# Moving DMA issues between three engines' queues in a fused linear-attention and FFN kernel

## What was changed

The load of a weight copy moves from SyncE's program to ScalarE's, in every tile; it stands there behind the copies and silus of the chunk whose projection frees the slot. In state tiles the next loads of x move from SyncE to GpSimd, whose queue of DMAs has semaphores of its own for them, and the second pair of x's transposes comes one chunk earlier. v has three buffers instead of two.

```diff
     def xsem(self, m):
-        return (f"x{self.xhome(m)}", 16 * len(self.xprev(m)) + 16)
+        n = len([i for i in self.xprev(m) if self.x_by_pool(i) == self.x_by_pool(m)])
+        if self.x_by_pool(m):
+            return (f"xp{self.xhome(m) // 2}", 32 * n + 32)
+        return (f"x{self.xhome(m)}", 16 * n + 16)
...
-    vp = [sb(f"s_v{i}", [128, TT]) for i in range(2)]
+    vp = [sb(f"s_v{i}", [128, TT]) for i in range(3)]
...
+        def weights(u, cc):                      # ScalarE
+            i = p.wpos[(u, cc)] + NW
+            if i >= len(p.uses) or p.wfirst[i]:
+                return
+            sl, nxt = i % NW, p.uses[i][1]
+            act.wait_ge(sem("pe_proj"), i - NW + 1)
+            if p.wkept[i]:
+                act.wait_ge(sem(f"wkeep{sl}"), p.wkept[i])
+            act.wait_ge(sem(p.wscr[nxt][0]), p.wscr[nxt][1])
+            act.dma_start(out=wr[sl], in_=wscr[nxt]).then_inc(sem(f"wload{sl}"), 16)
...
         def silu_v(u, j):
-            if a >= 2:
-                act.wait_ge(sem(f"vturn{(a - 2) % NR}"), 16 * ((a - 2) // NR + 1))
-            act.activation(out=vp[a % 2], in_=pR[p.bank[("conv", u, V_ + j)]],
+            if a >= 3:
+                act.wait_ge(sem(f"vturn{(a - 3) % NR}"), 16 * ((a - 3) // NR + 1))
+            act.activation(out=vp[a % 3], in_=pR[p.bank[("conv", u, V_ + j)]],
...
                 pre_copy(u, V_ + 3)              # state tile; the other pairs alike
+                weights(u, V_ + 2)
+                weights(u, V_ + 3)
...
                 pre_copy(u, Q_ + a)              # own tile
+                weights(u, V_ + a)
+                weights(u, Q_ + a)
...
             silu_z(u, a)
+                weights(u, Z_ + a)
...
+        def x_load(m):                           # GpSimd
+            pool.wait_ge(sem("v_norm"), p.xprev(m)[-1] + 1)
+            pool.dma_start(out=xhomes[p.xhome(m)], in_=xrow(m)).then_inc(sem(p.xsem(m)[0]), 16)
...
                     w_load(u, V_ + i)
+                    if i in (2, 4):
+                        x_load(p.xnext(4 * u + 2 + i))
+                        x_load(p.xnext(4 * u + 3 + i))
...
         def weights(u, cc):                      # SyncE: keeps the storing of copies only
             if i + 2 < len(p.uses) and p.wfirst[i + 2]:
                 w_keep(i + 2)
-            i += NW
...
-            sp.dma_start(out=wr[sl], in_=wscr[nxt]).then_inc(sem(f"wload{sl}"), 16)
...
-                    if i in (1, 4):
-                        x_turn(m + (0 if i == 1 else 2))
-                        x_turn(m + (1 if i == 1 else 3))
+                    if i in (1, 3):
+                        x_turn(m + i - 1, False)
+                        x_turn(m + i, False)
```

More of the change, by code:

```diff
@@ L191, in lnprev, with x_by_pool @@
         return [i for i in range(m) if self.lnhome(i) == self.lnhome(m)]
+    def x_by_pool(self, m):
+        return self.npre > 0 and 8 <= m < 4 * self.npre + 6
     def xsem(self, m):
-        return (f"x{self.xhome(m)}", 16 * len(self.xprev(m)) + 16)
+        n = len([i for i in self.xprev(m) if self.x_by_pool(i) == self.x_by_pool(m)])
+        if self.x_by_pool(m):
+            return (f"xp{self.xhome(m) // 2}", 32 * n + 32)
+        return (f"x{self.xhome(m)}", 16 * n + 16)
     def turned(self, m):
@@ L938, in scalar_program @@
             pre_copy(u, K_ + 1)
+            weights(u, K_)
+            weights(u, K_ + 1)
             if late is not None:
@@ L946, in scalar_program @@
             pre_copy(u, K_ + 3)
+            weights(u, K_ + 2)
+            weights(u, K_ + 3)
             silu_k(u, 2)
@@ L951, in scalar_program @@
             pre_copy(u, K_ + 5)
+            weights(u, K_ + 4)
+            weights(u, K_ + 5)
             if u == 0:
@@ L960, in scalar_program @@
             pre_copy(u, K_ + 7)
+            weights(u, K_ + 6)
+            weights(u, K_ + 7)
             if u == 0:
@@ L969, in scalar_program @@
                 pre_copy(u, V_ + 1)
+                weights(u, V_)
+                weights(u, V_ + 1)
                 if u == 0:
@@ L981, in scalar_program @@
                 pre_copy(u, V_ + 5)
+                weights(u, V_ + 4)
+                weights(u, V_ + 5)
                 silu_v(u, 4)
@@ L984, in scalar_program @@
                 pre_copy(u, V_ + 7)
+                weights(u, V_ + 6)
+                weights(u, V_ + 7)
                 silu_v(u, 6)
@@ L1005, in scalar_program @@
                 silu_z(u, a)
+                weights(u, Z_ + a)
                 silu_q(u, a)
                 pre_copy(u, Q_ + b)
+                weights(u, V_ + b)
+                weights(u, Q_ + b)
                 if u == 0 and k == 0:
@@ L1015, in scalar_program @@
                 silu_z(u, b)
+                weights(u, Z_ + b)
                 silu_q(u, b)
@@ L1643, in wout_load @@
                 const("c_bias", biasb, d_bias.broadcast_to([128, 1024]))
+        def x_load(m):
+            if m >= 4 * NT:
+                return
+            pool.wait_ge(sem("v_norm"), p.xprev(m)[-1] + 1)
+            pool.dma_start(out=xhomes[p.xhome(m)], in_=xrow(m)).then_inc(sem(p.xsem(m)[0]), 16)
         const("c_bones32", bones32.rearrange("p a b -> p (a b)"), d_bones32)
@@ L1766, in w_keep, with x_turn @@
             sp.dma_start(out=wscr[p.uses[i][1]], in_=wr[i % NW]).then_inc(sem(f"wkeep{i % NW}"), 16)
-        def x_turn(m):
+        def x_turn(m, load=True):
             if m >= 4 * NT:
@@ L1778, in x_turn @@
                                    in_=lnhomes[p.lnhome(m)]).then_inc(sem(p.turned(m)[0]), 16)
-            x_load(p.xnext(m))
+            if load:
+                x_load(p.xnext(m))
         def k_turn(u, i):
@@ L1796, in v_turn @@
                     sp.wait_ge(sem("pe_state"), a - NR + 1)
-            sp.dma_start_transpose(out=vt[a % NR], in_=vp[a % 2]).then_inc(sem(f"vturn{a % NR}"), 16)
+            sp.dma_start_transpose(out=vt[a % NR], in_=vp[a % 3]).then_inc(sem(f"vturn{a % NR}"), 16)
         def xr_load(u, c):
```

## The program it belongs to

```python
x = x + attn(layernorm(x), W_qkv, conv_w, W_z, W_b, W_a, dt_bias, A_log, W_out)
x = x + ffn(layernorm(x), G1_R, G2_R, G1_I, G2_I, bias_real, bias_imag)   # x: 4 x 4096 x 1024, f32

def attn(x, ...):                        # D = 1024, H = 16 heads of 64
    mixed = silu(causal_conv4(x @ W_qkv.T))          # 3072 channels, 4 taps each
    q, k, v = split(mixed)               # heads; q and k are l2-normed, q * 64 ** -0.5
    z, beta = x @ W_z.T, sigmoid(x @ W_b.T)
    g = -exp(A_log) * softplus(x @ W_a.T + dt_bias)
    S = 0
    for t in range(4096):
        S = S * exp(g[t]) + outer(k[t], v[t] * beta[t])
        o[t] = q[t] @ S
    return (o * rsqrt(mean(o * o) + 1e-6) * silu(z)) @ W_out.T

def ffn(x, ...):                         # complex linear layer; W_real, W_imag unfolded from G1, G2
    return concat(xr @ W_real.T - xi @ W_imag.T + br, xr @ W_imag.T + xi @ W_real.T + bi)
```

## Where the time went without the edit

| what | before |
|---|---|
| time, median of 3 runs | 803.61 us |
| the profiled execution's own time | 801.38 us |
| its span, on core 3 | 799.7 us |
| spans of the odd cores (state and own tiles) | 795.6 to 799.7 us |
| spans of the even cores (own tiles alone) | 761.2 to 765.9 us |
| TensorE busy, core 3 | 667.1 us (83%) |
| ScalarE busy, core 3 | 359.1 us (45%) |
| share of the span in the chain that ended last: TensorE / DMA / ScalarE / SyncE's queue / VectorE | 49 / 11 / 10 / 10 / 8% |
| issue of one weight copy on SyncE's queue, median (least, most) | 326 (319, 1289) ns, 144 of them |
| the same, from issue to landing, median | 3.5 us |

### Its profile

The page is one execution under the profiler, slowest core; times in us unless marked ns, Lnnn a source line. Parts: engine busy times, 40 slices in busy tenths (PEclk is TensorE's granted clock), DMA queues, the critical chain, the costliest instruction groups (busy, mean ns, idle before and its releaser), DMA issues.

```text
span 799.7 us, 16647 instructions; the slowest of 8 cores (761.2 to 799.7 us)
## 1 busy us (share of the span) xinstructions
PE 667.1 (83%) x4562; PEld 301.2 (38%) x4562; DVE 408.3 (51%) x871; ACT 359.1 (45%) x566; POOL 116.7 (15%) x198
## 2 busy tenths in 40 slices
PE   0699689789798798279989889997998999997566
PEld 0344334334243333034444434443444444443222
DVE  3477146046055155024576555578656356854375
ACT  1454165155164164035565567255446725654210
POOL 3110000000000001003333331133023112220000
PEclk9999999899899899589999999999999999999779
DMA  6999955955955959997999738275653925256014
GB/s 152 256 147 192 248 141 126 208 133 123 224 149 135 205 137 140 151 156 138 212 215 185 192 96 223 73 145 122 151 162 114 208 68 134 36 139 198 2 27 131
DMA packets 157425, 119.87 MB, mean 150 GB/s; under 512 B 120076, under 2 KB 121374, under 8 KB 157328
## 3 DMA queue, kind: packets, MB, share of 16 engines
q1 hardware_dynamic: 146384, 103.19, 55.7%
q0 software_dynamic: 10944, 15.53, 13.4%
HBM read 87.51 MB, written 15.32 MB: 129 GB/s over the span
## 4 chain that ended last, share of the span: by engine, by line
PE 49%; DMA 11%; ACT 10%; issue 10%; SPq 10%; DVE 8%; DVEq 1%; ACTq 0%
PE pRG L400 21%; PE pRG L414 10%; DMA s_vt<-s_v 6%; PE pRG L579 5%; PE pRG L546 5%; SPq L1777 4%; DMA s_kt<-s_k 3%; SPq L1797 2%; DMA s_lnxT<-s_ln 2%; ACT L817 2%; SPq L1747 1%; ACT s_v L817 1%; PE pO L498 1%; PE pA L463 1%; SPq L1786 1%
## 5 line engine op out<-in xcount | busy, mean ns | idle before, releaser
L400 PE MATMUL pRG<-s_lnxT,s_w 128*128 128x512 bf16 x1408 | 345.1, 390 | 2.6 <-ACT s_v L817 2.2
L400 PEld LDWEIGHTS pRG<-s_lnxT,s_w 128*128 128x128 bf16 x1408 | 131.0, 100 | 156.6 <-issue 19.4
L414 PE MATMUL pRG<-s_pre,s_diag 128*128 128x512 bf16 x608 | 159.9, 386 | 23.0 <-DVE s_pre L1116 14.2
L1116 DVE CAST s_pre<-pRG 128x512 bf16<-128x512 f32 x76 | 52.6, 692 | 152.7 <-PE pRG L400 152.2
L817 ACT ACTIVATE s_v<-pRG 128x512 bf16<-128x512 f32 x64 | 37.8, 597 | 124.8 <-DMA s_vt<-s_v 101.5
L414 PEld LDWEIGHTS pRG<-s_pre,s_diag 128*128 128x128 bf16 x608 | 56.6, 100 | 92.7 <-issue 36.6
L795 ACT CAST s_pre<-pRG 128x512 bf16<-128x512 f32 x76 | 44.3, 583 | 76.9 <-PE pRG L400 76.9
L1224 DVE TENSOR_TENSOR s_kt<-s_kt,s_ekT 128x512 bf16<-128x512 bf16 x64 | 41.6, 685 | 53.7 <-DMA s_kt<-s_k 52.8
L498 PE MATMUL pO<-s_vt,s_kt 128*64 128x64 bf16 x512 | 20.9, 205 | 42.4 <-DMA s_vt<-s_v 36.4
L805 ACT ACTIVATE s_k<-pRG 128x512 bf16<-128x512 f32 x64 | 38.2, 596 | 31.2 <-PE pRG L414 28.4
L1621 POOL TENSOR_SCALAR_AFFINE_SELECT s_dsb<-s_dsb 128x1024 bf16<-128x1024 bf16 x24 | 27.8, 1157 | 162.8 <-ACT s_dsb L890 162.8
(11 more groups left out here) (131 smaller groups left out, 738.3 us busy)
## 6 DMA issues: line engine op xcount, KB each, us to landing
s_w<-wscr SPq DMA_DIRECT2D x144, 256.0 KB, 3.5
s_x<-x SPq DMA_DIRECT2D x24, 512.0 KB, 6.1
s_xa<-x SPq DMA_DIRECT2D x20, 512.0 KB, 5.5
s_w<-wcat POOLq DMA_DIRECT2D x32, 256.0 KB, 7.6
wscr<-s_w SPq DMA_DIRECT2D x32, 256.0 KB, 7.9
y<-s_x SPq DMA_DIRECT2D x12, 512.0 KB, 2.9
s_eb<-escr POOLq DMA_DIRECT2D x12, 256.0 KB, 6.8
s_wout<-woutd POOLq DMA_DIRECT2D x8, 256.0 KB, 6.2
```

The costliest lines, as they stand in the source:

```text
L400: ins = pe.matmul(ps, wr[i % NW][:, chunk(dc)], lnxT[u % 2][:, dc, :], start=(dc == 0), stop=(dc == 7))
L414: ins = pe.matmul(ps, dg[:, cc, chunk(tap)], pre[:, i % NB, tap:tap + 512], start=(tap == 0), stop=(tap == 3))
L1116: dve.tensor_copy(out=pre[:, i % NB, 3:515], in_=pR[p.bank[(u, cc)]]).then_inc(sem("v_pre"), 1)
```

## A guess before measuring

Odd cores set the end through state-tile waits: 799.7 us less 30 gives about 770; even cores 765.9 + 6 = 772, plus 4 us by which the median exceeds the longest span, gives 776 us, between 763 and 800.

## Measured

New time over old: 1.0145, so slower.

The change makes the kernel slower: 814.61 us (median of 4 runs, 812.15 to 819.88) against 803.61 us before, a ratio of 1.0145 with a 95% interval of 1.0075 to 1.0215. The forecast was 776 us, between 763 and 800. The profiled execution took 819.88 us. Some executions of every kernel fall into a slower state, in which the cores of one die run at a lower clock, so the time of a kernel is here the median of its other executions, and the ratios compare these alone.

The account below looks back on a forecast made before the run.

Parts of the forecast that it names:

- The third buffer of v: State tiles, odd cores: silu of v runs one buffer further ahead; with the issues leaving SyncE, 30 us back in all.
- Taking the weight loads out of SyncE's order: State tiles: transposes stand behind weight and x issues and waits; removing these, with the buffer, gives 30 us in all.
- x's loads on GpSimd: State tiles: x issues leave SyncE's order along with the weights'; no size of its own within the 30 us.
- ScalarE's extra work: Own tiles: some 33 issues of 0.33 us, 11 us a tile, mostly in idle time; even cores allowed 6 us.
- way to the other side: Even cores: every issue delays a silu or copy TensorE waits for, all 55 us paid, 825 us; slower had chance 0.12.

## Review

### Why the prediction was wrong

The forecast was 776 us, faster, and the kernel took 814.6 us against 803.6 before. It had two reasons for a gain, and one of them held. Times from different chips are compared here by their ratios to the kernel before on the same chip.

**The third buffer of v: right.** It was said that silu of v waits on the transposes because only two buffers stand between them, 101.5 us in all, and that one more buffer, together with the step below, would give about 30 us back on the odd cores, which set the end. With the third buffer alone the kernel took 781.0 us, 0.9725 of before (0.9693 to 0.9758), and the state tiles were done 22.5 us earlier (326.0 against 348.5 us, mean of the odd cores). The mechanism is shown, and it alone brings most of the 30 us.

**Taking the weight loads out of SyncE's order: the step that failed.** The prediction said that the transposes stand behind the weight issues and their waits in SyncE's one order, and that taking these out would speed the transposes up. It gave the move a price only in ScalarE's time for the issues, and none for what the loads do to the transposes once they are in a queue of their own. An issue of a weight load cost SyncE 0.33 us, and putting all weight loads back on SyncE while the rest of the change stayed gave 779.7 us, much the same as the buffer alone: no loss from that order is seen. What the move did was to put 256 KB a load into a second queue, whose transfers run on the same DMA engines beside the transposes. **This is the main cause of the slowdown: with the weights on ScalarE and the buffer, and nothing else changed, the kernel took 804.2 us (0.9972 of before), 20 us more than with the buffer alone, and in the whole change the move costs 35 us (814.6 against 779.7 us, 1.0145 against 0.9704 of before).** That the loss needs the bytes in that queue, and not ScalarE's issues and waits alone, is shown by the change with weight loads of an eighth of the bytes in state tiles: 782.7 us (0.9743), with every issue and wait of ScalarE in place. The same narrow loads on SyncE gave 773.2 us (0.9684), so with few bytes the choice of engine is worth some 5 us, with intervals that overlap, and with all bytes 35. In the trace the delay sits in the transposes: in the second to fourth state tile of the odd cores the first pair of x's transposes took a median of 12.0 us to land after the change, 6.7 with the weights back on SyncE, 5.7 with the weights on ScalarE but x's loads on SyncE, and 4.5 with the buffer alone; and TensorE's wait for the transposes of v, behind them in SyncE's queue, came to 32.5 us there instead of 17.3, 17.1 and 14.4.

The Trainium skill, page "DMA: Bandwidth & Descriptors", section "Queues, rings and completion order", says that each DMA engine takes turns between the queues that have work for it, a packet at a time; the landing times above agree with a queue of transposes that gets its turn later the more queues are busy. The same page, section "Issuing engines are not separate DMA queues", says that issuing from several engines saves only the time of the issue; here the three queues together filled 84% of the engines' time with the change and 85% with the weights back, so this agrees too, but the kernel's time differed by 35 us, of which the section says nothing. Packets of the single engines were not looked at, so that the turns as such are argued and not shown.

**x's loads on GpSimd.** They were part of the same step. With the weights on SyncE they cost nothing (779.7 us with them, 781.0 without), with the weights on ScalarE they cost some 14 us by the ratios (814.6 us with them, 799.2 with x's loads back on SyncE): a third busy queue hurts where a second is already there.

**ScalarE's extra work: about as forecast in the own tiles.** The prediction allowed the even cores 6 us for the issues in own tiles; they lost 2 to 5 us in the profiled executions. Its way to the other side, that every issue delays ScalarE by 11 us a tile, 55 in all, would have put the even cores at the end at 825 us; they stayed at 763 to 774 us. (An even core issues 128 such loads, 42 us in all and not 55.) Slower was what came, but not by this way: nothing in the prediction weighed what the transfers do to one another. A wait that it left out, ScalarE standing before the store of a copy for 13.1 us in the first tile of core 3, is real, but with the first tile's loads back on SyncE the kernel took 814.2 us: no gain is left of it. In the first own tile of the odd cores ScalarE's weight loads cost some 5 us (109.5 against 104.1 us, both with narrow loads in the state tiles and whole ones in own tiles); whether by the issues or by the queue is not shown.

**What stays open.** With GpSimd issuing the state tiles' weight loads the kernel took 788.1 us, 10 us more than with the buffer alone by the ratios, where the loads from ScalarE cost 20. The two differ most in the last state tile (63.9 against 73.5 us), where GpSimd also loads `W_out`: under GpSimd these loads share a queue with the weights, under ScalarE they are a third queue. That fits the account, but no run tests it, and the whole change, with its three queues, loses nothing in that tile (64.6 us against 64.1 with the buffer alone). So a part of the cost that belongs to ScalarE's program when the loads are whole is not excluded either.

### What to carry to other kernels

In the runs with whole loads the DMA engines of core 1 were busy for 82 to 86% of the stretch with state tiles, and there moving bulk loads out of the queue of small, urgent transfers did not clear the way for those: it set the bulk beside them. Before moving issues to another engine, ask whether the issues (here 0.33 us each) or the bytes are what the waiting transfer stands behind, and test each part alone: here a third buffer was worth 22 us, and the move around it took 35 us away.

### What the runs showed of the hardware that was not expected

- The issue of a DMA transpose is no constant. That of x's first pair took 1.22 us at the median and 2.27 at most on core 1 before (60 to 360 us); after the change it had a median of 3.43 us and a maximum of 7.85 us on that core (60 to 345 us), with no change to the instruction. SyncE is held that long, and all that stands behind it.
- An idle TensorE pays twice. After the 15.36 us of a transpose of v on core 1 the next eight projection matmuls took 3.25 us, later ones 1.85 us; after another wait, of 8.37 us on core 3, the first eight took 3.53 us and the next eight 1.83. The granted clock of these two stretches on core 3 (the third number from the end of the lines below) was 0.50 and 1.00, the two levels of 1.2 and 2.4 GHz; the lower one followed an idle stretch both times. Over the state tiles of core 1 (60 to 345 us) the granted clock was 0.89 after the change and 0.93 with the buffer alone.

```profile
275.20:278.70 3.50, 3.50 (x9) 1.24 (x10) 0.00 (x0) 0.00 (x0) 0.00 (x0) 0.50 1.15 157
280.70:282.50 1.80, 1.80 (x9) 0.82 (x10) 0.69 (x1) 0.46 (x1) 0.00 (x0) 1.00 0.09 18
```
